# A Mamba recurrence on chunks of 64 tokens in place of 128, in a four-layer network on one core

### What is the reference?

```python
zxbcdt = (hidden_states @ W_in + b_in) * mup_vector
z, xBC, dt = ...                                   # 2048, 2048 + 2*8*32, 32 wide
xBC = silu(causal_conv4(xBC) + conv_b)
x, Bm, Cm = ...                                    # (H=32, P=64), (G=8, S=32), (G=8, S=32)
dt = softplus(dt + dt_bias)
a = exp(dt * -exp(A_log))                          # one decay per token and head
db = dt[..., None, None] * x[..., None] * Bh[:, :, :, None, :]
states = associative_scan((a2*a1, a2*s1 + s2))     # s_t = a_t s_{t-1} + db_t
y = einsum('blhps,blhs->blhp', states, Ch) + D_param * x
y = y * silu(z); y = y * rsqrt(mean_over_group(y*y) + 1e-5) * norm_w
return y @ W_out + b_out
```

### What does the change do?

Chunks are 64 tokens long. The 128 partitions hold two chunks (s = 0, 1) at once: the even ones in partitions 0 to 63, the odd ones in 64 to 127. LT then holds 64 x 64 matrices, one scan of 512 columns covers two heads, and one VectorE instruction multiplies all four heads' matrices by the products of B and C; GpSimd's part of that goes. There are eight states per half in place of four. The selecting weights for the decay rows and for C's decay are made by GpSimd for each group, and the rows of decays and of products lie in two tiles, Ra and Rp. In the diff, cut to its core, "+" and "-" are as usual.

```diff
 class Mamba:
-        self.LT = sb(WK0 + 12304, 4, 8, 128)
+        self.LT = sb(WK0 + 12304, 2, 4, 256).rearrange("p c h (i t) -> p c h i t", i=4)
+        self.H = [sb(WK0 + 14352 + 64 * i, 64) for i in range(8)]
+        self.selA = [net.sbr(WK0 + 14864 + 512 * i, 4, 128) for i in range(2)]
+        self.selP = [net.sbr(WK0 + 15888 + 256 * i, 2, 128) for i in range(2)]
...
 class MambaSteps, dve_piece:
-            e.tensor_copy(R[0:32, j * 512:j * 512 + 512], net.PS[0:32, 6 + j % 2, :]).then_inc(self.r.sem, 1)
+            for s in range(2):
+                e.tensor_copy(R[32 * s:32 * s + 32, j * 256:j * 256 + 256].rearrange("p (i t) -> p i t", i=4),
+                              net.PS[0:32, 6 + j % 2, :].rearrange("p (i s t) -> p s i t", i=4, s=2)[:, s]).then_inc(
+                                  self.r.sem, 1)
...
             for i in range(4 * j, 4 * j + 4):
-                o = slice(i * 128, i * 128 + 128)
-                e.tensor_tensor_scan(R[32:64, o], R[0:32, o], net.ones[0:32, :], 1.0, ALU.mult,
+                o = slice(i * 64, i * 64 + 64)
+                e.tensor_tensor_scan(R[64:128, o], R[0:64, o], net.ones[0:64, 0:64], 1.0, ALU.mult,
                                      ALU.mult).then_inc(self.prod.sem, 1)
...
 class MambaScan:
-        "pe": {"raw": (-2.5, -2), "scan": (-1.1, -1, -0.8, -0.6), "xd": (-0.75, -0.6), "cp": (-0.2,),
-             "cb": (-0.74,), "st": (0.05,), "within": (0.25,), "across": (0.6,), "gate": (0.15, 0.3), "var": (1.45,),
+        "pe": {"raw": (-2.5, -2), "scan": (-1.1, -0.8), "xd": (-0.75, -0.6), "cp": (-0.2,),
+             "cb": (-0.74,), "st": (0.05, 0.2), "within": (0.25, 0.35), "across": (0.6,), "gate": (0.15, 0.3), "var": (1.45,),
...
-             "scan": (-1, -0.8, -0.65, -0.5), "xd": (-0.65, -0.4), "cp": (-0.25,), "bd": (-0.4,), "cb": (-0.4,),
-             "h": (0.2, 0.3, 0.3, 0.5), "end": (0.65, 0.7)},
-        "pool": {"raw": (-2.45, -2.2), "sel": (-1.1,), "cb": (-0.5,), "gate": (0.55, 0.6), "square": (1.15,),
+             "scan": (-1, -0.65), "xd": (-0.65, -0.4), "cp": (-0.25,), "bd": (-0.4,), "cb": (-0.4,),
+             "h": (0.2, 0.2, 0.3, 0.3, 0.3, 0.3, 0.5, 0.5), "end": (0.65, 0.7)},
+        "pool": {"raw": (-2.45, -2.2), "sel": (-2.3,), "gate": (0.55, 0.6), "square": (1.15,),
...
     pe, "scan":
-                e.matmul(p, m.pair[:, hh:hh + 1].broadcast_to([128, 128]), m.R[:, tok], start=True,
-                         stop=True).then_inc(P.sem, 1)
+                w.wait_ge(self.pooled, self.gn["sel", n // 2 * 2])
+                for j in range(2):
+                    t = e.matmul(p[:, 256 * j:256 * j + 256], m.selA[g % 2][:, 2 * step[2] + j, :], m.Ra[:, cols],
+                                 start=True, stop=True)
     pe, "cp":
-                e.matmul(p, m.sel[g % 2], m.R[:, tok], start=True, stop=True).then_inc(P.sem, 1)
+                for s in range(2):
+                    t = e.matmul(p.rearrange("p (i s t) -> p s i t", i=4, s=2)[:, s], m.selP[g % 2][:, s, :],
+                                 m.Rp[:, cols], start=True, stop=True)
     pe, "cb":
                 for i in range(4):
-                    o = slice(c4 * 512 + i * 128, c4 * 512 + i * 128 + 128)
-                    t = e.matmul(p[:, i * 128:i * 128 + 128], m.BC[q, g // 4, o], m.BC[q, 2 + g // 4, o], start=True,
-                                 stop=True)
+                    for s in range(2):
+                        o = slice(c4 * 512 + i * 128 + s * 64, c4 * 512 + i * 128 + s * 64 + 64)
+                        t = e.matmul(p[64 * s:64 * s + 64, i * 64:i * 64 + 64], m.BC[q, g // 4, o],
+                                     m.BC[q, 2 + g // 4, o], start=True, stop=True)
     pe, "st" (two steps, s = 0 and 1):
-                        t = e.matmul(S[32 * h:32 * h + 32, i, :], m.Bd[:, i, h, :],
-                                     m.XD[:, 4 * c4 + i, h * 64:h * 64 + 64], start=True, stop=True)
+                        t = e.matmul(S[32 * h:32 * h + 32, 2 * i + s, :], m.Bd[q, i, h, :],
+                                     m.XD[q, 4 * c4 + i, h * 64:h * 64 + 64], start=True, stop=True)
     pe, "within" (two steps):
                     for h in range(4):
+                        s = h // 2 if step[2] == 0 else 1 - h // 2
+                        q = slice(64 * s, 64 * s + 64)
                         r = slice(64 * (h % 2), 64 * (h % 2) + 64)
-                        t = e.matmul(net.PS[r, self.Y[h // 2], v], m.XD[:, c, h * 64:h * 64 + 64], m.LT[:, h, c, :],
-                                     start=(i == 0), stop=True, skip_group_check=True)
+                        v = slice(i * 128 + s * 64, i * 128 + s * 64 + 64)
+                        t = e.matmul(net.PS[r, self.Y[h // 2], v], m.XD[q, c, h * 64:h * 64 + 64],
+                                     m.LT[q, c4, h, i, :], start=(i == 0 and step[2] == 0), stop=True,
+                                     skip_group_check=True)
     pe, "across":
-                for i in range(4):
-                    c = 4 * c4 + i
+                for i in range(8):
+                    c = 8 * c4 + i
...
     act, "cb":
-                e.activation(m.CB, self.bank(step, self.B), ACT.Copy).then_inc(A.sem, 1)
+                e.activation(m.CB, self.bank(step, self.B)[:, 0:256], ACT.Copy).then_inc(A.sem, 1)
     dve, "scan" (two steps in place of four):
-                e.tensor_tensor_scan(m.LT[:, h, four, :].rearrange("p a b -> p (a b)"), self.bank(step, self.B),
-                                     m.ident4, 0.0, ALU.mult, ALU.add).then_inc(D.sem, 1)
+                e.tensor_tensor_scan(m.LT[:, c4, 2 * h:2 * h + 2].rearrange("p h a b -> p (h a b)"), self.bank(step, self.B),
+                                     m.ident8, 0.0, ALU.mult, ALU.add).then_inc(D.sem, 1)
     dve, "cb":
-                t = m.LT[:, 0:3, four, :].rearrange("p h a b -> p h (a b)")
-                e.tensor_tensor(t, t, m.CB.unsqueeze(1).broadcast_to([128, 3, 512]), ALU.mult).then_inc(D.sem, 1)
+                t = m.LT[:, c4].rearrange("p h a b -> p h (a b)")
+                e.tensor_tensor(t, t, m.CB.unsqueeze(1).broadcast_to([128, 4, 256]), ALU.mult).then_inc(D.sem, 1)
     dve, "h" (eight steps in place of four):
-                    e.scalar_tensor_tensor(new, old, m.ach[:, 4 * c4 + i:4 * c4 + i + 1], S[:, i, :], ALU.mult,
+                    e.scalar_tensor_tensor(new, old, m.ach[:, 8 * c4 + i:8 * c4 + i + 1], S[:, i, :], ALU.mult,
                                            ALU.add).then_inc(D.sem, 1)
     pool:
-            elif kind == "cb":
...
-                t = m.LT[:, 3, n % 2 * 4:n % 2 * 4 + 4, :].rearrange("p a b -> p (a b)")
-                e.tensor_tensor(t, t, m.CB, ALU.mult).then_inc(G.sem, 1)
```

More of the change, by code:

```diff
@@ L1439, in __init__ @@
         self.Crep = sb(WA0 + 15936, 1024)
-        self.sel = [net.sbr(R0 + 128 * i, 128) for i in range(2)]
-        self.ident4 = sb(EX0, 512)
+        self.ident8 = sb(EX0, 512)
         self.dt = sb(EX0 + 512, 16, 32)
@@ L1491, in __init__ @@
         self.turned = s("d_turned", 4)
-        self.r = s("d_rows", 4)
+        self.r = s("d_rows", 8)
         self.prod = s("d_products", 17)
@@ L1496, in __init__ @@
         self.wide = net.sb(WA0 + 13376 + 512 * 5, 512)
-        self.rows = net.sb(WA0 + 16448, 2048)
+        self.rows = net.sb(WA0 + 16448, 1024)
     def pe_begin(self, e, w):
@@ L1537, in act_piece @@
             w.wait_ge(self.prod, 17)
-            for j in (2 * n - 40, 2 * n - 39):
+            high, q = ((m.Ra, slice(0, 64)), (m.Rp, slice(64, 128)))[n - 20]
+            for j in range(2):
                 o = slice(j * 512, j * 512 + 512)
-                e.activation(m.R[0:64, o], self.rows[0:64, o], ACT.Copy).then_inc(self.high.sem, 1)
+                e.activation(high[q, o], self.rows[q, o], ACT.Copy).then_inc(self.high.sem, 1)
         if 10 <= n < 18:
@@ L1720, in last_chunk @@
     def last_chunk(n, i):
-        return n % 2 == 1 and i == 3
+        return n % 2 == 1 and i == 7
     @staticmethod
     def state(n, i):
-        return n // 2 * 7 + n % 2 * 4 + i
+        return n // 2 * 15 + n % 2 * 8 + i
     @staticmethod
     def reader(st):
-        c = st % 7 + 1
-        return st // 7 * 2 + c // 4
+        c = st % 15 + 1
+        return st // 15 * 2 + c // 8
     def wait_read(self, w):
@@ L1828, in pe @@
                 w.wait_ge(self.results, self.dn["cb", n])
-                w.wait_ge(self.pooled, self.gn["cb", n])
                 w.wait_ge(self.results, self.dn["xd", n, 0])
                 w.wait_ge(self.results, self.dn["xd", n, 1])
+                if step[2]:
+                    w.wait_ge(P, self.pn["within", n, 0])
                 if n > 0:
@@ L1844, in pe @@
                 w.wait_ge(self.results, self.dn["cp", n])
-                w.wait_ge(self.results, self.dn["h", n, 2])
-                for i in range(4):
-                    c = 4 * c4 + i
+                w.wait_ge(self.results, self.dn["h", n, 5])
+                for i in range(8):
```

(24 more changed lines are left out.)

59 lines of the change are left out of this document (33 added, 26 removed).

### What did one profiled run look like?

One profiled execution on the slowest core, in us unless ns is written; L12 is line 12 of the kernel. 1 busy time (PEld: TensorE's weight loads), 2 busy tenths in 40 slices (PEclk: granted clock), 3 DMA queues, 4 the chain that ended last, 5 costly groups with the idle time before them and its releaser, 6 DMA issues.

```text
span 2785.9 us, 35158 instructions
## 1 busy us (share of the span) xinstructions
PE 2633.5 (95%) x13426; PEld 1670.9 (60%) x13426; DVE 1671.9 (60%) x3408; ACT 1069.7 (38%) x1954; POOL 944.4 (34%) x921
## 2 busy tenths in 40 slices
PE   7988988999999999999999998889999999979996
PEld 4445544664656556566566565646666666756896
DVE  6676672227575664755763324678888988844323
ACT  2534552114444443544444112433444444332221
POOL 3221210003232231322321003426767767754222
PEclk8999999999999999999999999979999999989998
DMA  6222211017000000000000200000000000035123
GB/s 189 62 61 64 60 46 61 0 46 105 1 1 1 1 1 1 1 1 1 0 16 1 105 0 31 1 16 12 16 16 12 16 13 16 13 125 191 58 73 135
DMA packets 57112, 109.11 MB, mean 39 GB/s; under 512 B 13792, under 2 KB 32480, under 8 KB 55792
## 3 DMA queue, kind: packets, MB, share of 16 engines
q1 hardware_dynamic: 53152, 96.47, 12.4%
q0 software_dynamic: 3792, 10.39, 1.0%
HBM read 71.16 MB, written 27.08 MB: 35 GB/s over the span
## 4 chain that ended last, share of the span: by engine, by line
PE 87%; DVE 7%; ACT 2%; issue 1%; DMA 1%; POOL 1%; SPq 1%; POOLq 0%; DVEq 0%; ACTq 0%
PE ps L1256 9%; PE ps L1238 8%; PE ps L1771 5%; PE ps L1247 5%; PE ps L1228 5%; PE ps L1812 4%; PE ps L378 4%; PE ps L1265 4%; PE ps L360 4%; PE ps L365 4%; PE ps L1874 4%; PE ps L2889 3%; PE ps L2913 3%; PE ps L697 2%; PE ps L721 2%; PE ps L1840 2%
## 5 line engine op out<-in xcount | busy, mean ns | idle before, releaser
L1256 PE MATMUL ps<-back 128*128 128x512 f32 x576 | 292.0, 596 | 0.3 <-ACT back L1299 0.3
L1299 ACT ACTIVATE back<-ps 128x512 f32<-128x512 f32 x288 | 170.1, 597 | 266.2 <-PE ps L1247 264.5
L1294 ACT ACTIVATE back<-ps,front 128x128 f32<-128x128 f32 (+7 forms) x256 | 189.1, 739 | 71.7 <-DVE front L1345 70.0
L1388 POOL TENSOR_TENSOR back<-back 128x512 f32<-128x512 f32 x72 | 91.4, 1270 | 362.0 <-DVE back L1333 361.9
L1247 PEld LDWEIGHTS ps<-front,back 128*128 128x128 f32 x1152 | 140.8, 141 | 118.4 <-issue 95.0
L1398 POOL TENSOR_SCALAR back<-back,front 128x128 f32<-128x128 f32 (+5 forms) x192 | 142.5, 746 | 191.3 <-DVE front L1364 188.5
L809 ACT ACTIVATE back<-ps 128x1024 f32<-128x1024 f32 (+1 forms) x192 | 150.8, 811 | 128.2 <-PE ps L721 127.7
L1345 DVE TENSOR_REDUCE front<-ps 128x1 f32<-128x128 f32 (+7 forms) x256 | 194.0, 758 | 8.8
L1974 DVE TENSOR_TENSOR_SCAN back<-ps,back 128x512 f32<-128x512 f32 x128 | 155.9, 1218 | 50.4 <-PE ps L1784 50.1
L1338 DVE TENSOR_TENSOR ps<-ps,front 128x128 f32<-128x128 f32 x256 | 76.1, 297 | 165.8 <-PE ps L1238 165.8
L1247 PE MATMUL ps<-front,back 128*128 128x128 f32 x1152 | 170.5, 273 | 3.4 <-DVE back L1370 3.4
(11 more groups left out here) (319 smaller groups left out, 5694.1 us busy)
## 6 DMA issues: line engine op xcount, KB each, us to landing
whole<-l_w SPq DMA_DIRECT2D x32, 512.0 KB, 5.2
front<-back SPq DMA_DIRECT2D x128, 64.0 KB, 2.0
rounded<-qh SPq DMA_DIRECT2D x28, 256.0 KB
rounded<-kh SPq DMA_DIRECT2D x56, 128.0 KB
front<-xg SPq DMA_DIRECT2D x47, 129.0 KB
xg<-front SPq DMA_DIRECT2D x2, 3008.0 KB, 35.8
front<-l_win SPq DMA_DIRECT2D x1, 4640.0 KB, 17.7
front<-l_wgu SPq DMA_DIRECT2D x2, 2048.0 KB, 13.5
```

What stands on the lines that cost most here:

```text
L1256: e.matmul(PS[:, 7, :], self.V[:, j, G % 4 * 128:G % 4 * 128 + 128], self.turned(("turn", n, j)), start=(j == 0), stop=(j == qt)).then_inc ...
L1294: e.activation(self.P[n % 2][:, h, :nk], s[:, :nk], ACT.Exp, bias=st[:, 0, h:h + 1], scale=1.0, accum_out=st[:, 1, h:h + 1]).then_inc(A.se ...
L1299: e.activation(self.turned(step), self.bank(step), ACT.Copy).then_inc(A.sem, 1)
```

### How fast was the old version?

| | |
|---|---|
| time, median of 3 (lowest, highest) | 2790.08 us (2783.35, 2790.38) |
| profiled execution: its own time, span | 2787.64 us, 2785.9 us |
| TensorE matmul, weight load | 2633.5 us (95%), 1670.9 us (60%) |
| VectorE | 1671.9 us (60%) |
| ScalarE | 1069.7 us (38%) |
| GpSimd | 944.4 us (34%) |
| chain that ended last | TensorE 87%, VectorE 7%, ScalarE 2% |

### Faster or slower?

Change in run time: -1.0%.

The new kernel takes 2758.07 us in the median of four runs (2754.86 to 2762.73), the old one 2788.6 us (2783.35 to 2790.38): a ratio of 0.9895, 95% interval 0.9875 to 0.9915. The profiled execution has a span of 2757.2 us against 2785.9.

The account below looks back on a forecast made before the run. The prediction took TensorE as the bound: its pieces summed to -0.83 us per half sequence, times 32 -27 us, and with a first half starting some 2 us earlier about -29 us, giving 2761 us, range 2740 to 2782.

Parts of the forecast that it names:

- 27 us from TensorE's steps: Recurrence: TensorE's pieces sum to -0.83 us per half sequence, times 32, giving -27 us.
- only TensorE's own time counts, what VectorE and GpSimd save buys nothing: From 2000 us TensorE is busy 99.94 of 100 us; VectorE and GpSimd savings buy no time unless ending a wait.
- B-C products: Products step (L1805): 1.08 us becomes 16 records of 64 columns, two side by side, about 0.6: -0.48 per half.
- 18 ns a record: Price of a small TensorE record in four tiles, from the state product (L1824): 0.58 us for 32 records.
- The term within: Within a chunk (L1840): 1.90 us for 32 records becomes 64 records, four at once, 1.15: -0.75 per half.
- the second step of states: States (L1824): twice the matmuls, +0.58 us per half.
- the term across chunks: Across chunks (L1857): 1.03 us becomes 64 records, 1.15: +0.12 us per half.
- The feared case: Small matmuls in 64-row tiles don't overlap, 36 ns a record: +83 us, 2873 us; slower given 0.08.
- C's decay and all further shape changes: C's decay in two matmuls and more changes of tile shape on TensorE: +0.10 us per half.
- The decay rows: Decay rows (L1784): 4 x 0.23 us becomes four matmuls of half the columns, about 0.13 each: -0.40 per half.
- Some 2 us earlier: The first half starts some 2 us earlier, since its VectorE scans stand in front of TensorE there.
- With more room: VectorE loses two 1218 ns scans per half, gains four 271 ns state updates, so stays below TensorE with more room.

### Why was the prediction right?

The kernel became 30 us faster mainly because TensorE, busy for 99.3% of the recurrence, has less to do per half sequence: its busy time there fell from 589.2 to 567.2 us and the recurrence's span from 593.3 to 571.9. Another 5.2 us came from the stage ahead and 4.3 us from the recurrence's lead. Forecast were 2761 us, measured 2758.07 us (ratio 0.9895, 0.9875 to 0.9915).

The mechanism was right, but that the total came so close is in part luck. The forecast wanted 27 us from TensorE's steps. Where TensorE doesn't wait, the new kernel saves 0.55 us per half and not 0.83, which is 18 us over 32 halves. The missing 9 us were made up by something that the forecast didn't have: TensorE's clock was granted at the lower level for 24 us less in these three parts of the new profile (20.4 us in place of 44.4). At 1.2 in place of 2.4 GHz a busy TensorE loses at most half of such time. By this estimate the clock is worth up to 5.1 us in the recurrence and 3.2 in the lead; in the stage ahead it measured 2.6. That is some 11 of the 28.7 us of span. Why the clock stood lower in the old kernel no run shows.

- **The bound.** The step "only TensorE's own time counts, what VectorE and GpSimd save buys nothing" holds for GpSimd's saving in the recurrence. With GpSimd's quarter of the decay multiply put back the kernel took 2757.15 us and the recurrence the same 571.9 us. So the part of the change with one VectorE instruction for four heads has no share in the result. With only the old kernel's B-C products narrowed to 64 columns, the kernel lost 17.8 us (13 to 22) and the recurrence 15.6, against 15.0 from the step's 1.08 and 0.61 us.
- **The price of a small record.** From the states' old step (32 records in 0.58 us, four tiles at once) 18 ns a record was carried to steps that did not exist yet. The term within came to 0.62 + 0.63 us for 64 records, 19.5 ns each (1.15 us forecast), B-C products to 0.61 us (0.6), the second step of states to +0.58 us (+0.58), the term across chunks to 1.09 us for 64 records (1.15). The feared case, tiles that don't overlap, did not come about: the small tiles overlapped in the old kernel as well when its term within was cut up alone.
- **The term that was mis-sized: changes of tile shape.** The forecast gave C's decay and all further shape changes 0.10 us per half. A full-array step right behind a step of small tiles takes 0.15 to 0.20 us longer (the decay rows 0.43 for 0.23 us, transposes 0.59 for 0.44, the gate 1.91 for 1.72), and the new order has six such places per half where the old had four. The decay rows therefore saved 0.26 us a half and not 0.40 (4 x 0.23 before, 0.43 + 0.23 after), and the transposes lost 0.15. With -0.65 within (-0.75 forecast), -0.47 for the B-C products, +0.58 for the states, +0.11 across (0.81 to 0.97 us in one half, 1.03 to 1.09 in the next) and -0.05 for C's decay the pieces add up to -0.59 us a half, near the -0.55 of the repeating halves. That the order of the steps costs this, and not the work, is shown by a reordering alone: with three such places in place of six TensorE's busy time in the recurrence fell by another 15.3 us at the same full clock, the recurrence to 556.4 us and the kernel to 2745.11 us. The Trainium skill, TensorEngine Tiling (Array Packing), section Key Properties, says that changing the tiling mode drains TensorE. The traces agree in so far as the way from small tiles to the full array costs time; between two small shapes they show nothing: the term within takes 0.62 us behind the full array, behind the B-C products' 32-row tiles and ahead of them. Whether that time is a drain, or a first full-array weight load that is not made ahead (such a load takes 0.19 us in the trace), no run tells apart.
- **A term that was left out: the stage ahead.** The stage that makes running products takes 90.1 us in place of 95.3 from its dt matmuls to the first convolution matmul. Sixteen scans of 64 columns on 64 partitions take 262 ns in the median where those of 128 columns on 32 partitions took 400, and that stage's TensorE waits for VectorE there. With eight of them made twice the stage took 95.3 us again, but with 14 us at the lower clock; at that clock it takes 92.7 us without them. So VectorE's work is worth 2.6 us, and the clock the other 2.6. The forecast looked at the recurrence only.
- **The lead.** "Some 2 us earlier" was 4.3. With the first half's two scans doubled the lead went from 38.7 back to 41.2 us, but at the clock of that run it is 40.2 us without them: the two scans are worth about 1.0 us. The old lead had 20.0 us at the lower clock and the new one 13.6, an estimated 3.2 us, which is the rest.
- **VectorE is nearer than the busy shares say.** "With more room" is true of its busy time (77.90 us in 100 for 85.17), not of its place in the chain. Eight state updates in a row, a convolution tap among them, stand ahead of the scan that frees a bank for TensorE's transposes: 8 waits with 2.9 us in all between 1890 and 2420 us. In 26 halves at full clock the kernel therefore gained 11.2 us and not the 14 of TensorE's steps, no more than narrowing the B-C products alone gave there (11.7). Taking one shape change away cut TensorE's busy time by the forecast 6 us, but these waits grew to 7.6 us and the recurrence lost only 1.2 us. Four changes fewer, with the states made later, cut the busy time by 15.5 us and added 11.4 us of idle time: 4.1 us gained. VectorE's scan put first on top of that made the kernel 34 us slower than the new one: TensorE idled for 31 us in place of 4.7, and its clock fell to the lower level for 65 us of the recurrence, where the new kernel had none.

The fastest kernel of the study is the reordered one with TensorE's states side by side early, the term within around the B-C products, and VectorE's updates ahead of the taps: 2740.65 us, ratio 0.9853 (0.9838 to 0.9868) to the kernel before. The one with TensorE's order alone, at 0.9867 (0.9852 to 0.9882), can't be told from it.

### What carries over to other kernels?

Where one engine is busy throughout, add up its own records step by step, and take the price of a new small step from an old one of the same tile pattern: here 18 ns forecast 17 to 19.5. Count the places where TensorE comes back from small tiles to the full array, at 0.15 to 0.20 us each, and put small-tile steps side by side; but place the step that releases another engine's in-order chain early, since a reordering that delays it gives the gain back. For differences under a per cent, read a stage between two fixed instructions in the trace (571.8 to 571.9 us in four profiles) rather than whole times that scatter by 4 to 15 us, split it into busy and idle time of the bound engine, and compare only stretches with the same granted clock: here half of what the stage ahead seemed to gain was clock.

### What did the runs show of the hardware?

The return from small tiles to the full array costs 0.15 to 0.20 us on the next step, while entering small tiles, or going from one small shape to another, shows no cost: 0.58 to 0.63 us for 32 records wherever the step stood. Waiting on the step just before on the same engine costs little too: 0.04 us of issue, and the two steps of states took 0.62 and 0.54 us where most such steps take 0.58 and 0.47. TensorE's granted clock falls to the lower level inside a stage in some profiles and not in others (0 to 65 us of the recurrence), and the same stage is longer by 2.6 us for 7 us more of it.
